# Two slots instead of seven for a comparison matrix in a graph network's scatter stage

## The chip, the cores and the metric

One core of a Trainium2 chip runs the whole program. The metric is device time in microseconds of one execution; lower is better. The engines are PE (TensorE), DVE (VectorE), ACT (ScalarE), POOL (GpSimd) and SP (SyncE, which here only issues DMAs).

## The reference

Four graph layers with residual and layer norm, over 6250 nodes of 256 features and 100000 edges sorted by destination:

```
x = layernorm(x + L0(x))   # relu([x, segment_sum(edge_weight * x[src], dst)] @ W + b)
x = layernorm(x + L1(x))   # two attention layers with a softmax over each node's incoming edges
x = layernorm(x + L2(x))   # segment_sum(edge_weight * (x @ W + b)[src], dst)
x = layernorm(x + L3(x))   # three normalised graph convolutions, edge gate from a small MLP
```

Only the first layer's sum, `segment_sum(edge_weight * x[src], dst)`, and a preparation that runs beside it matter for this change.

## The kernel before

`scatter_by_source` is the first large stage. The edges are cut in tiles of 128, and a loop runs over `RING` = 16 tiles an iteration, 49 iterations (784 tiles), each in two halves of `HALF` = 8 tiles. For each tile k of an iteration:

- DVE builds two 128x128 matrices by comparison: `onehots` (L1823, edge to destination lane) and `same_source` (L1825, from `source_row`, the sources of half an iteration broadcast to all lanes).
- PE multiplies them into `cross_bank` (L1751) and takes counts (L1757, which raises `crossed`); ACT copies the product out (L1709); PE multiplies it with the window of x (L1728, raises `multiplied`), ACT copies the result into `rows` (L1686), and POOL adds the rows to `support` in HBM by an indirect DMA (L1606).
- DVE may build tile k once PE has crossed tile k - 4.
- After each half DVE finds repeated sources in the other half's `source_row` (L1781), makes the scatter's index (L1795), and adds the histogram (L1835).

In the first pass a second, smaller job is woven in: edges of the list's tail that share destination and source are summed, five tiles an iteration. There are `NEAR` = 7 comparisons, r = 0 to 6. `compare(i, r)` on DVE (L1807) stands ahead of tile k = 2(r + 1) and writes a matrix of one to three blocks into `same_edge`, from `tail_row`. `add_same(i, r)` on PE (L1739) stands in step k = 2(r + 1), behind that step's cross and counts and the rows matmul of k - 1; it multiplies those blocks with `near_values` into `totals` and raises `same_used` with its last matmul. ACT copies the totals out once an iteration (L1697). In the profile each fp32 matmul counts as two.

SP's queue is a list written by hand. For each iteration it waits for the last comparison of the iteration before and loads `tail_row` (L1637), and then, for each half, it waits for PE and loads the window of x (L1655), writes zeros to the matrix of later stages (L1645), waits for `same_source` of the same half one iteration earlier and loads `source_row` (L1659), and writes zeros again. The first two lines of it:

```
sync.wait_ge(s.same_ready, i * NEAR + 1)
sync.dma_start(tail_row[:], g.key_row[...]...).then_inc(s.tail_loaded, 16)
```

`same_ready` starts at 1 and rises by one for each comparison.

Of the kernel before, what the change touches and what calls it, by code (L numbers as in the profile page):

```python
# [9 lines left out]
P = 128  # L10
# [17 lines left out]
NEAR = TAIL_BATCH + 2  # L28
# [58 lines left out]
def tiles_of(stack, nc):  # L87
    def sbuf(name, shape, dtype=FP32):
        return stack.enter_context(nc.sbuf_tensor(f"{name}_{nc.next_id()}", shape, dtype))

    def psum(name, shape=(P, 512), dtype=FP32):
        return stack.enter_context(nc.psum_tensor(f"{name}_{nc.next_id()}", list(shape), dtype))

    return sbuf, psum
# [1451 lines left out]
def scatter_by_source(nc, g, support, spare, scratch, zeros, histogram, first_pass):  # L1546
# [8 lines left out]
    with ExitStack() as stack:  # L1555
        sbuf, psum = tiles_of(stack, nc)
# [11 lines left out]
        if first_pass:  # L1568

            width = NEAR * P  # L1570
            tail_row = sbuf("tail_row", [P, width])
            same_edge = sbuf("same_edge", [P, NEAR, 3 * P])
            near_values = sbuf("near_values", [P, NEAR, 2])
            totals = psum("totals")[:, 0:2 * TAIL_BATCH].rearrange("p (t v) -> p t v", v=2)
        cross_bank = [psum(f"cross_bank{n}") for n in range(2)]
# [3 lines left out]
        with phase(nc, "kept", "x_loaded0", "x_loaded1", "row_loaded0", "row_loaded1", "own", "index_ready",  # L1579
# [97 lines left out]
            @block.scalar  # L1677
            def _(act):
                act.sem_inc(s.cross_copied, 2)
                act.sem_inc(s.rows_ready, 2)  # L1680

                def copy_rows(i, k):
                    act.wait_ge(s.multiplied, i * RING + (RING + k + 1))

                    act.wait_ge(scattered[k % HALF], i * 32 + 16 * (k // HALF + 2))
                    nc.scalar.copy(rows[:, k % HALF, :], rows_bank[k % 2][:, 0:g.features]).then_inc(s.rows_ready, 1)  # L1686

                def copy_near(i):

                    nc.scalar.copy(near_values[:], g.tail_pair[:, bass.ds(i * TAIL_BATCH, NEAR), :]  # L1690
                                   ).then_inc(s.near_ready, 1)

                def keep_totals(i):

                    act.wait_ge(s.same_used, i * NEAR + 2 * NEAR)
                    act.sem_inc(s.issued, 1)
                    nc.scalar.copy(g.matrix_value[:, bass.ds(i * TAIL_BATCH, TAIL_BATCH), :], totals  # L1697
                                   ).then_inc(s.near_ready, 1)

                if first_pass:  # L1700
                    copy_near(0)
                with act.Fori(0, g.tiles // RING) as i:
                    for k in range(RING):
                        if k % HALF == 0:
                            nc.scalar.copy(values[:, k // HALF, :, :],
                                           g.edge_values[:, bass.ds(i * RING + k, HALF), :]
                                           ).then_inc(s.values_ready, 1)
                        act.wait_ge(s.crossed, i * RING + (BUFS + k + 1))
                        nc.scalar.copy(cross[:, k % BUFS, :], cross_bank[k % 2][:, 0:P]).then_inc(s.cross_copied, 1)  # L1709
                        if k > 0:  # L1710
                            copy_rows(i, k - 1)
                    copy_rows(i, RING - 1)
                    if first_pass:
                        keep_totals(i)
                        copy_near(i + 1)

            @block.tensor
            def _(pe):
                pe.sem_inc(s.crossed, BUFS)
                pe.sem_inc(s.multiplied, RING)  # L1720

                def multiply(i, k):
                    if k % HALF == 0:
                        pe.wait_ge(x_loaded[k // HALF], i * 16 + 16)
                    pe.wait_ge(s.cross_copied, i * RING + (k + 3))

                    pe.wait_ge(s.rows_ready, i * RING + (k + 1))
                    nc.tensor.matmul(rows_bank[k % 2][:, 0:g.features], cross[:, k % BUFS, :],  # L1728
                                     x_window[:, k // HALF, :], start=True, stop=True).then_inc(s.multiplied, 1)

                def add_same(i, r):

                    low, high = max(1, r - 1), min(TAIL_BATCH, r + 1)
                    pe.wait_ge(s.same_ready, i * NEAR + (r + 2))
                    if r == 0:

                        pe.wait_ge(s.near_ready, i * 2 + 1)
                    for w in range(low, high + 1):
                        done = nc.tensor.matmul(totals[:, w - 1, :], same_edge[:, r, (w - low) * P:(w - low + 1) * P],  # L1739
                                                near_values[:, r, :], start=r == 0, stop=r == NEAR - 1)  # L1740
                    done.then_inc(s.same_used, 1)

                if first_pass:
                    pe.sem_inc(s.same_used, NEAR)
                with pe.Fori(0, g.tiles // RING) as i:
                    for k in range(RING):
                        b = k % BUFS
                        pe.wait_ge(s.matrices, i * RING + (RING + k + 1))

                        pe.wait_ge(s.cross_copied, i * RING + (k + 1))  # L1750
                        nc.tensor.matmul(cross_bank[k % 2][:, 0:P], onehots[:, b, :], same_source[:, b, :],  # L1751
                                         start=True, stop=True)
                        if k % HALF == 0:
                            pe.wait_ge(s.values_ready, i * 2 + (k // HALF + 1))

                            pe.wait_ge(s.counted, i * 2 + (k // HALF + 1))
                        nc.tensor.matmul(counts_bank[k // HALF][0:3, 0:P], values[:, k // HALF, k % HALF, :],  # L1757
                                         onehots[:, b, :], start=(k % HALF == 0), stop=(k % HALF == HALF - 1)
                                         ).then_inc(s.crossed, 1)
                        if k > 0:  # L1760
                            multiply(i, k - 1)
                        if first_pass and k % 2 == 0 and k > 0:
                            add_same(i, k // 2 - 1)
                    multiply(i, RING - 1)

            @block.vector
            def _(dve):
# [30 lines left out]
                def compare(i, r):  # L1798

                    low, high = max(1, r - 1), min(TAIL_BATCH, r + 1)  # L1800
                    if r == 0:
                        dve.wait_ge(s.tail_loaded, i * 16 + 16)

                    dve.wait_ge(s.same_used, i * NEAR + (r + 1))
                    if r == NEAR - 1:
                        dve.sem_inc(s.issued, 1)
                    nc.vector.tensor_scalar(same_edge[:, r, 0:(high - low + 1) * P], tail_row[:, low * P:(high + 1) * P],  # L1807
                                            g.tail_key[:, bass.ds(i * TAIL_BATCH + r, 1)], None, ALU.is_equal
                                            ).then_inc(s.same_ready, 1)

# [1620 lines left out]
```

## Time and profile before

| | us |
|---|---|
| three runs | 7431.15, 7448.35, 7461.19 |
| median | 7448.35 |
| the profiled execution's own time | 7431.15 |
| its span in the profile | 7429.4 |
| PE, DVE, ACT, POOL busy in the span | 6098.9, 3388.5, 1434.5, 5086.0 |
| the stage of the change, from its first tile to its last | 114 to 1815 |
| idle time of DVE's L1781 before `source_row` landed | 260.1 |

Busy times of engines overlap, so they don't add to the span. A share of busy time says little about one stage; what matters in the stage is which wait ends last in each iteration.

### The profile page before, as it was taken

The numbers are of one execution on the slowest core, as the hardware profiler recorded it, in microseconds if no ns is written. First come the engines' busy times: TensorE is split into PE (matmuls) and PEld (weight loads), VectorE is DVE, ScalarE is ACT, GpSimd is POOL, SyncE is SP. The second block draws the span as 40 slices with busy tenths as digits, with TensorE's granted clock in tenths as the row PEclk, the third lists the DMA queues.
The fourth block names the chain that finished last, engine by engine and source line by source line (L and its number), as shares of the span: only waits on it lengthen the run. The fifth ranks groups of instructions, "written<-read, shape, count | busy, mean of one in ns | idle before, by whom it ended". The sixth has DMA issues, their size and how long they took to land. (4 is left out here: it accounts for less than half of the span.)

```text
span 7429.4 us, 120663 instructions
## 1 busy us (share of the span) xinstructions
PE 6098.9 (82%) x30188; PEld 4301.1 (58%) x30188; DVE 3388.5 (46%) x13118; ACT 1434.5 (19%) x5010; POOL 5086.0 (68%) x4839
## 2 busy tenths in 40 slices
PE   3888778887744888877777769998899989998997
PEld 2555555555633555556666656666566656665565
DVE  4444444443534666655555543444233323333444
ACT  1333333332210222211222221111000100010001
POOL 3677777777765777757777757666577767767776
PEclk9777777777877999995555559999899999999998
DMA  8988778886423444433333339887799889979996
GB/s 270 213 176 187 165 165 180 169 170 131 142 73 89 117 116 116 116 89 85 84 78 83 81 100 315 284 283 224 256 318 303 272 287 318 303 250 313 309 309 219
DMA packets 752803, 1440.90 MB, mean 194 GB/s; under 512 B 155688, under 2 KB 483292, under 8 KB 749956
## 3 DMA queue, kind: packets, MB, share of 16 engines
q1 hardware_dynamic: 460276, 886.96, 35.5%
q0 software_dynamic: 289936, 523.75, 31.0%
q10 hardware_dynamic: 2304, 26.74, 0.9%
q8 instruction: 134, 2.20, 0.1%
q14 instruction: 153, 1.25, 0.1%
HBM read 1140.97 MB, written 295.98 MB: 193 GB/s over the span
## 5 line engine op out<-in xcount | busy, mean ns | idle before, releaser
L736 POOL DMA_INDIRECT rows<-gcn_rows,index x1632 | 1550.0, 950 | 660.0 <-issue 456.1
L1277 POOL DMA_INDIRECT rows<-gat_rows,index x1568 | 1503.3, 959 | 631.8 <-issue 455.7
L1606 POOL DMA_INDIRECT support<-rows,index x784 | 1215.5, 1550 | 503.7 <-issue 184.3
L832 PEld LDWEIGHTS bank<-onehots,rows 128*128 128x128 f32 x8704 | 1146.7, 194 | 603.4 <-issue 547.5
L832 PE MATMUL bank<-onehots,rows 128*128 128x128 f32 x8704 | 1183.6, 279 | 153.9 <-DMA rows<-gcn_rows,index 72.9
L1408 PE MATMUL bank<-onehots,rows 128*128 128x128 f32 (+1 forms) x4704 | 947.0, 338 | 321.0 <-DVE rows L1484 320.6
L1408 PEld LDWEIGHTS bank<-onehots,rows 128*128 128x128 f32 (+1 forms) x4704 | 720.0, 202 | 525.1 <-issue 319.6
L844 PE MATMUL dense_bank<-matrix,edge_space 128*128 128x512 f32 x1792 | 890.9, 618 | 0.0
L1751 PE MATMUL cross_bank<-same_source,onehots 128*128 128x128 f32 x1568 | 427.1, 362 | 382.8 <-DVE same_source L1825 382.8
L736 POOL DMA_INDIRECT rows<-norm,index x544 | 517.8, 952 | 281.9 <-issue 153.6
L844 PE MATMUL dense_bank<-alpha,edge_space 128*128 128x512 f32 x1344 | 672.6, 622 | 12.4 <-DVE acc L899 12.4
L1728 PE MATMUL rows_bank<-x_window,cross 128*128 128x256 f32 x1568 | 659.3, 514 | 0.0
L1751 PEld LDWEIGHTS cross_bank<-same_source,onehots 128*128 128x128 f32 x1568 | 333.4, 242 | 472.5 <-issue 341.7
L881 DVE TENSOR_SCALAR onehots<-iota,half_offset,edge_values 128x128 f32<-128x128 f32 x2176 | 589.4, 363 | 27.8 <-issue 8.8
L1823 DVE TENSOR_SCALAR onehots<-iota,half_offset 128x128 f32<-128x128 f32 x784 | 245.5, 313 | 457.0 <-PE counts_bank L1757 375.1
L844 PEld LDWEIGHTS dense_bank<-matrix,edge_space 128*128 128x128 f32 x1792 | 309.4, 192 | 239.1 <-issue 237.8
L1728 PEld LDWEIGHTS rows_bank<-x_window,cross 128*128 128x128 f32 x1568 | 284.1, 227 | 221.6 <-issue 215.4
L1686 ACT COPY rows<-rows_bank 128x256 f32<-128x256 f32 x784 | 292.0, 372 | 408.9 <-PE rows_bank L1728 397.8
L1479 DVE TENSOR_SCALAR onehots<-iota,half_offset 128x128 f32<-128x128 f32 x1568 | 360.9, 305 | 8.7
L1757 PE MATMUL counts_bank<-onehots,values 128*3 128x128 f32 x1568 | 359.0, 319 | 0.0
L1709 ACT COPY cross<-cross_bank 128x128 f32<-128x128 f32 x784 | 208.6, 266 | 776.1 <-PE counts_bank L1757 774.8
L844 PEld LDWEIGHTS dense_bank<-alpha,edge_space 128*128 128x128 f32 x1344 | 234.7, 193 | 196.6 <-issue 195.1
(305 smaller groups left out, 7265.6 us busy)
## 6 DMA issues: line engine op xcount, KB each, us to landing
matrix<-matrix SPq DMA_DIRECT2D x448, 512.0 KB
alpha<-matrix SPq DMA_DIRECT2D x336, 512.0 KB
matrix<-zeros SPq DMA_DIRECT2D x196, 512.0 KB
edge_space<-gcn_rows SPq DMA_DIRECT2D x588, 128.0 KB
dst_row<-in_dst_flat SPq DMA_DIRECT2D x100, 512.0 KB
source_row<-in_src_flat SPq DMA_DIRECT2D x99, 512.0 KB, 7.0
support<-zeros ACTq DMA_DIRECT2D x16, 1632.0 KB, 28.0
rows<-gcn_rows,index POOLq DMA_INDIRECT x1632
```

Of the source, the lines that this page charges most:

```text
L736: nc.gpsimd.indirect_dma_start(rows[:, k, :], None, table, bass.IndirectOffsetOnAxis(ap=index[:, k:k + 1], axis=0),).then_inc(gathered[k], 16)
L832: done = nc.tensor.matmul(by_chunk(banks[h])[:, c, :], rows[:, k, c * P:(c + 1) * P], onehots[:, k, :], start=first and c == 0, stop=final ...
L844: done = nc.tensor.matmul(dense_banks[c][:, 0:GROUP], table_rows[:, n, c * P:(c + 1) * P], matrix[n].rearrange("p (n v) -> p n v", v=2)[:, ...
L881: made = nc.vector.tensor_scalar(onehots[:, k, :], g.iota[:], g.half_offset[:, tile], weights[:, 0, tile], ALU.is_equal, ALU.mult)
L1277: nc.gpsimd.indirect_dma_start(rows[:, k, :], None, table, bass.IndirectOffsetOnAxis(ap=index[:, k:k + 1], axis=0),).then_inc(gathered[k], 16)
L1408: done = nc.tensor.matmul(to, left, onehots[:, k, :], start=first and c == 0, stop=final and c == chunks - 1)
L1479: made = nc.vector.tensor_scalar(onehots[:, k, :], g.iota[:], g.half_offset[:, bass.ds(i * RING + k, 1)], None, ALU.is_equal)
L1606: nc.gpsimd.indirect_dma_start(support[k % COPIES], bass.IndirectOffsetOnAxis(ap=index[:, k // HALF, k % HALF:k % HALF + 1], axis=0), rows ...
L1686: nc.scalar.copy(rows[:, k % HALF, :], rows_bank[k % 2][:, 0:g.features]).then_inc(s.rows_ready, 1)
L1728: nc.tensor.matmul(rows_bank[k % 2][:, 0:g.features], cross[:, k % BUFS, :], x_window[:, k // HALF, :], start=True, stop=True).then_inc(s. ...
L1751: nc.tensor.matmul(cross_bank[k % 2][:, 0:P], onehots[:, b, :], same_source[:, b, :], start=True, stop=True)
L1757: nc.tensor.matmul(counts_bank[k // HALF][0:3, 0:P], values[:, k // HALF, k % HALF, :], onehots[:, b, :], start=(k % HALF == 0), stop=(k % ...
```

## The change

`same_edge` has two slots in place of seven, and comparison r uses slot r % 2. As a slot is now used again within the iteration, the waits that guard it change: DVE's comparison r waits for the matmuls of comparison r - 2 of the same iteration (for r of 0 and 1, for all of the iteration before), where it waited for those of comparison r of the iteration before. The starting value of `same_used` goes from 7 to 2, and ACT's wait constant follows it, for the same condition.

```
-            same_edge = sbuf("same_edge", [P, NEAR, 3 * P])
+            same_edge = sbuf("same_edge", [P, 2, 3 * P])
...
-                    act.wait_ge(s.same_used, i * NEAR + 2 * NEAR)
+                    act.wait_ge(s.same_used, i * NEAR + (NEAR + 2))
...
-                        done = nc.tensor.matmul(totals[:, w - 1, :], same_edge[:, r, (w - low) * P:(w - low + 1) * P],
+                        done = nc.tensor.matmul(totals[:, w - 1, :], same_edge[:, r % 2, (w - low) * P:(w - low + 1) * P],
...
-                    pe.sem_inc(s.same_used, NEAR)
+                    pe.sem_inc(s.same_used, 2)
...
-                    dve.wait_ge(s.same_used, i * NEAR + (r + 1))
+                    dve.wait_ge(s.same_used, i * NEAR + max(2, r + 1))
...
-                    nc.vector.tensor_scalar(same_edge[:, r, 0:(high - low + 1) * P], tail_row[:, low * P:(high + 1) * P],
+                    nc.vector.tensor_scalar(same_edge[:, r % 2, 0:(high - low + 1) * P], tail_row[:, low * P:(high + 1) * P],
```

## Rows read from the trace of the kernel before

**Rows 1.** Windows: length, busy PE, PEld, DVE, ACT, POOL, clock, DMA share, GB/s.
```profile
114.00:1815.00 1701.00, 1397.01 (x6174) 929.51 (x6174) 781.07 (x3772) 526.64 (x1763) 1212.45 (x782) 0.77 0.83 178
```
**Rows 2.** Waits of SP's queue, 100 to 1830 us: total us, times, longest.
```profile
SPq L1637 <- DVE same_edge L1807: 1005.0, 48, 25.4
```
**Rows 3.** Waits of all engines, 100 to 1830 us.
```profile
DVE scrap L1781 <- DMA source_row<-in_src_flat: 260.1, 55, 12.7
```
**Rows 4.** Timeline of DVE, second half of an iteration: start us, us taken.
```profile
1037.62 0.51 DVE L1807 TENSOR_SCALAR same_edge<-tail_row,tail_key 128x256 f32<-128x256 f32 x1
...
1040.71 0.29 DVE L1823 TENSOR_SCALAR onehots<-iota,half_offset 128x128 f32<-128x128 f32 x1 [2.14 <-PE counts_bank L1757]
...
1041.18 0.51 DVE L1807 TENSOR_SCALAR same_edge<-tail_row,tail_key 128x128 f32<-128x128 f32 x1
...
1051.43 0.35 DVE L1781 SCALAR_TENSOR_TENSOR scrap<-source_row,edge_space,earlier 128x128 f32<-128x128 int32 x1 [5.82 <-DMA source_row<-in_src_flat]
```
**Rows 5.** Timeline of SP's queue, its loads for the next iteration.
```profile
1041.85 0.33 SPq L1637 DMA_DIRECT2D tail_row<-key_row  x1
...
1044.18 0.33 SPq L1659 DMA_DIRECT2D source_row<-in_src_flat  x1
...
1051.48 0.33 SPq L1655 DMA_DIRECT2D x_window<-in_x  x1
```
**Rows 6.** Timelines: comparison 6, add_same(4), in iterations 1 and 48; comparison 6 in 49.
```profile
132.91 0.28 DVE L1807 TENSOR_SCALAR same_edge<-tail_row,tail_key 128x128 f32<-128x128 f32 x1
...
135.31 0.85 PE L1739 MATMUL totals<-near_values,same_edge 128*128 128x2 f32 x6
...
1767.81 0.29 DVE L1807 TENSOR_SCALAR same_edge<-tail_row,tail_key 128x128 f32<-128x128 f32 x1
...
1770.26 0.87 PE L1739 MATMUL totals<-near_values,same_edge 128*128 128x2 f32 x6
...
1801.72 0.29 DVE L1807 TENSOR_SCALAR same_edge<-tail_row,tail_key 128x128 f32<-128x128 f32 x1
```
**Rows 7.** Timeline of DVE, first half of the same iteration.
```profile
1025.47 0.42 DVE L1807 TENSOR_SCALAR same_edge<-tail_row,tail_key 128x384 f32<-128x384 f32 x1
1026.91 0.28 DVE L1823 TENSOR_SCALAR onehots<-iota,half_offset 128x128 f32<-128x128 f32 x1 [1.02 <-PE counts_bank L1757]
...
1028.29 0.48 DVE L1823 TENSOR_SCALAR onehots<-iota,half_offset 128x128 f32<-128x128 f32 x1 [0.84 <-PE counts_bank L1757]
...
1034.14 0.28 DVE L1835 TENSOR_TENSOR histogram<-histogram,counts_bank 3x128 f32 x1 [2.13 <-PE counts_bank L1757]
```
**Rows 8.** Timeline of PE, the same iteration; ends are modelled.
```profile
1027.23 0.28 PE L1739 MATMUL totals<-near_values,same_edge 128*128 128x2 f32 x2
...
1038.15 1.28 PE L1739 MATMUL totals<-near_values,same_edge 128*128 128x2 f32 x6
1039.29 0.77 PE L1751 MATMUL cross_bank<-same_source,onehots 128*128 128x128 f32 x2
1039.99 0.59 PE L1757 MATMUL counts_bank<-onehots,values 128*3 128x128 f32 x2
...
1041.53 0.63 PE L1751 MATMUL cross_bank<-same_source,onehots 128*128 128x128 f32 x2
...
1043.56 0.73 PE L1739 MATMUL totals<-near_values,same_edge 128*128 128x2 f32 x6
1044.15 0.47 PE L1751 MATMUL cross_bank<-same_source,onehots 128*128 128x128 f32 x2
...
1045.40 0.38 PE L1751 MATMUL cross_bank<-same_source,onehots 128*128 128x128 f32 x2
...
1057.55 0.79 PE L1751 MATMUL cross_bank<-same_source,onehots 128*128 128x128 f32 x2 [6.25 <-DVE same_source L1825]
```
**Rows 9.** The tile view of source_row: its loads, issue to landing.
```profile
DMA to landing us min/median/max: 4.8/7.0/8.5
```
**Rows 10.** Groups by line and form, 100 to 1830 us: busy, mean ns, idle before.
```profile
L1606 POOL DMA_INDIRECT support<-rows,index x784 | 1215.5, 1550 | 503.7 <-issue 184.3 <-ACT rows L1686 163.6 <-DMA support<-rows,index 155.8
```

## The prediction, made before the changed kernel was run

> **What bounds the kernel now.** The diff touches one stage, so I first read the windows table cut at that stage's ends [rows 1]: it takes 1701 of 7429.4 us, no engine is full in it (PE 1397 us, POOL 1212, DVE 781), and PE's granted clock is 0.77, a mix of the full and the half level. The rest never touches `same_edge`. When every engine has gaps, a loop of waits sets the time, so I read SP's own waits next [rows 2]: SP stands 1005.0 us in 48 waits of L1637, the load of `tail_row`, until DVE has written `same_edge`. The code says which: `same_ready` reaches its value with compare(6), which DVE runs ahead of tile k = 14. Behind this wait, in SP's order, are `x_window` and `source_row` of the next iteration. DVE in turn waits 260.1 us for `source_row` [rows 3]. The two waits close a ring.
>
> One turn of it, around 1041 us. DVE starts compare(6) at 1041.18 [rows 4]; SP issues `tail_row` at 1041.85 and `source_row` at 1044.18 [rows 5]; DVE has idled 5.82 us when its first L1781 starts at 1051.43 on the landed row [rows 4]. Then come that index half, tile 0, PE's tiles, and compare(6) again, held by "PE is at most four tiles behind DVE". The first compare(6) starts at 132.91 and the last, the 49th, at 1801.72 [rows 6]: 1668.81 / 48 = 34.77 us a turn. Whatever delays compare(6) delays the turn, unless DVE's idle time on `source_row` is not really on the ring.
>
> **The change, part by part.** (1) `same_edge` shrinks from seven slots to two. No instruction is added or removed: 343 comparisons, 735 matmuls and all DMAs stay, and ACT's wait is the same condition with another constant. The freed memory is used by nothing. Price zero, gain zero.
>
> (2) DVE's wait before compare(r). Before, it wants the matmuls of r of the iteration before, long done (hardly any idle time stands before L1807, [rows 4, 7]). Now it wants add_same(r - 2) of the same iteration for r of 2 and more, and all seven of the last iteration for r of 0 and 1. PE runs add_same(r) in step k = 2(r + 1), after that step's cross and counts and after the rows matmul of k - 1; DVE runs compare(r) ahead of tile 2(r + 1), up to four tiles ahead. So DVE now waits for the end of PE's step k - 4 where it waited for its counts, and does so one comparison earlier. For r of 0 and 1 the matmuls asked for ended before DVE's idle wait on `source_row`: nothing.
>
> compare(2): starts at 1025.47, add_same(0) ends at 1027.23 + 0.28 = 1027.51 [rows 7, 8], so 2.2 us later with 0.13 us for the release. That release is read from counts of tile 9, 1039.99 + 0.59 = 1040.58, to DVE's start at 1040.71 [rows 4, 8]. Tile 6 then starts at about 1028.0 instead of 1026.91 and tile 7 at 1028.5 instead of 1028.29. Behind them wait the second index half and the histogram add, and the latter idles 2.13 us for PE anyway [rows 7]; that cover hides 0.2 us. Without it the 2.2 us would count: that is a rival below. compare(3) and (4) want adds from before the middle of the iteration: nothing. compare(5): starts at 1037.62, add_same(3) ends at 1038.15 + 1.28 = 1039.43 [rows 4, 8]: 1.9 us later, tile 12 with it. PE starts tile 12 only at 1045.40 [rows 8] and tile 13 waits for counts of tile 9 at 1040.71 in any case: hidden.
>
> compare(6): starts at 1041.18. add_same(4) ends at 1043.56 + 0.73 = 1044.29 [rows 4, 8]; with the release it starts at 1044.42, 3.24 us late. On DVE tiles 14 and 15 are behind it; a tile's two comparisons take about 0.5 us (1040.71 to 1041.18), so 14 is ready near 1045.2, before PE even starts tile 12, and 15 waits for counts of tile 11 as before: hidden. On SP `tail_row`, `x_window`, `source_row` and two writes of zeros are behind it: `source_row` goes out at 1047.4 instead of 1044.18. SP's next group (second half) goes at 1051.48 [rows 5], when PE's last rows matmul of the iteration releases it, and SP is free before that. Nothing hides the 3.24 us: DVE already idles 5.82 us for this very row. The idle time becomes 9 us, and PE, which waits for DVE's tile 0, starts later by as much.
>
> Over the first 48 iterations (the delay in the 49th has no load behind it) the distance from compare(6)'s start to add_same(4)'s end sums to 160.85 us, mean 3.35; the first is 136.16 - 132.91 = 3.25, the 48th 1771.13 - 1767.81 = 3.32 [rows 6]. With 0.13 for the release: 3.48 x 48 = 167 us.
>
> (3) The longer pause and PE's clock. The trace shows both levels: in one iteration the cross matmul pair of tile 10 takes 0.63 us and that of tile 12 takes 0.38, and a step takes 2.24 us (1039.29 to 1041.53) against 1.25 (1044.15 to 1045.40) [rows 8]. PE comes out of its present pause of 6.25 us at the half level already: the first cross pair takes 0.79 us [rows 8]. So a longer pause can't make the start slower; at worst it costs one more slow step, 1.0 us a turn or 48 us, and at best nothing. I take 0.2 us, 10 us in all, near the lower end for that reason. The Trainium skill (TensorE: Matmul & The Clock Gate, HAM oscillation) says that DMA waits between groups of matmuls bring the clock down, so that each group starts slow; by it the full 48 us might be due, and the sum would be 7646 us. The first matmuls after a pause bear it out, the length of the slow part less so.
>
> (4) The transfer itself. `source_row` lands 4.8 / 7.0 / 8.5 us after issue, minimum, median and maximum [rows 9]. It now leaves 3.5 us deeper into POOL's scatters, which take (1215.5 + 184.3) / 784 = 1.79 us each [rows 10] before as after. From -2.2 to +1.5 us a turn, -106 to +72 us; I take zero, as the neighbours in the queue are the same.
>
> Sum: 167 + 10 = 177 us on the profiled execution's own 7431 us (span 7429.4): 7608 us. The median of the three runs is 7448, 17 us above it, and a repeat may fall at either; I go half way, 7616 us. A measurement of this kernel tells from no change about 0.5%, 37 us.
>
> **The rivals.** *Two slots are enough* (no change): the ring could be slack because POOL and the DMA engines behind it are the true bound. For it: DMA share 0.83 [rows 1] and 155.8 us of POOL's idle time in waits for scatters to land [rows 10]. Against: POOL's own work is (1215.5 + 184.3 + 155.8) / 49 = 31.8 us a turn, under 34.77, and 163.6 us more it waits for ACT's rows, which come down the ring [rows 10]. Even if it were the bound, only a turn that stays at 34.77 absorbs all 3.48 us; the time would be 7431 to 7448 us, the profiled execution's or the median. The Trainium skill (Trainium Kernel Development and Optimization, Best Practices) advises to double-buffer in order to overlap transfers with compute; read as "two do", that gives this rival's time. Chance 5%.
>
> *The earlier compare counts too* (slower still): if compare(2)'s delay is not hidden by the histogram's wait, some 2.4 us more a turn pass on, 115 us: 7431 + 177 + 115 = 7723. Against: the histogram add behind these tiles waits 2.13 us for PE, so PE is the later of the two there, and DVE gives away 0.2 [rows 7]. It decides once DVE's delay at tile 7 exceeds those 2.13 us. Chance 7%.
>
> *The later transfer is quicker* (the other side): `tail_row`, zeros and `source_row` go out when more of the scatters have landed, and POOL's 155.8 us shrink with it. It gives a gain only from the point where issue to landing is under 7.0 - 3.5 = 3.5 us. At 3.0 us it would be 7431 - 24 = 7407 us. The shortest landing seen is 4.8 us [rows 9], where the change still costs (3.48 - 2.2) x 48 = 61 us (7492). Chance of a gain 3%; a smaller cut of the landing time belongs to the forecast's range.
>
> **How the numbers follow.** The forecast has 85%, the rivals 5, 7 and 3: so faster 0.03, same 0.05, slower 0.85 + 0.07 = 0.92. Low end: half of the transfer's possible gain, 7431 + 167 - 53 = 7545, set to 7550. High end: the full clock term and the median's offset, 7431 + 167 + 48 + 17 = 7663, set to 7665. Outside lie the rivals, 15%, and the outermost parts of the transfer's spread, under 2 in 10 together.
>
> **What would show it.** Right: L1807 now has idle time released by PE's L1739, mostly before comparison 6, near 3 us; idle time of L1781 on `source_row` rises from 260 to about 430 us; the distance between compare(6)s is near 38.3 us; issue to landing stays near 7 us; the stage is about 170 to 180 us longer and the rest the same within 10 us. PE's cross matmuls wait longer for DVE only at tile 0. Wrong would be a DVE idle time on `source_row` that shrinks as the wait on PE appears (then the ring was not the bound), new idle time of PE at tiles 4 to 14 (the earlier compares count), or a turn longer than 39.5 us (clock or transfer).

## The result, and the profile after

Two slots cost 2.5%: the ratio of the changed kernel to the one before is 1.0252, interval [1.0236, 1.0268]; medians 7642.0 and 7449.3 us. In a later repeat it was 1.0249 [1.0228, 1.0271], with a median of 7624.9 us. The forecast was 7616 us in a range of 7550 to 7665.

The profiled execution has a span of 7622.7 us, 193 longer than [rows 1]'s. First the windows table of the stage, with the same columns as there; the stage now ends near 2000 us.

```profile
114.00:2010.00 1896.00, 1394.61 (x6174) 925.98 (x6174) 780.72 (x3773) 526.75 (x1763) 1211.93 (x784) 0.75 0.75 160
```

Every engine does the same work in the same time, PE 1394.6 us against 1397.0; only the length grew. To compare like with like I cut both traces at the first operation of the next stage, a memset on DVE of the tile `one`: it starts at 1829.6 us before and 2014.6 after, 185 us of the 193. What follows takes 5599.8 and 5608.1 us; in eleven further profiles it took 5596 to 5622, so its 8 us can't be told from the spread between profiles.

The waits of the changed kernel, all engines and SP's queue (total us, times, longest), answer to [rows 2, 3, 10]:

```profile
PE cross_bank L1751 <- DVE same_source L1825: 569.8, 98, 82.2
DVE scrap L1781 <- DMA source_row<-in_src_flat: 440.1, 49, 12.9
POOL support L1606 <- ACT rows L1686: 399.5, 188, 20.4
DVE same_edge L1807 <- PE totals L1739: 349.9, 147, 3.9
DVE histogram L1835 <- PE counts_bank L1757: 113.4, 50, 3.6
DVE onehots L1823 <- PE counts_bank L1757: 40.7, 94, 0.7
```

```profile
SPq L1637 <- DVE same_edge L1807: 1367.8, 48, 32.4
```

There is a new row, L1807 waiting 349.9 us for PE's L1739, in three of the seven comparisons of each iteration (147 = 3 x 49). Before `source_row` DVE now idles 440.1 us, it was 260.1; SP's wait for the last comparison rose from 1005.0 to 1367.8; PE and, down the line, POOL (163.6 us before, [rows 10]) wait the more. The same view of before has, for PE and for two other waits of DVE:

```profile
PE cross_bank L1751 <- DVE same_source L1825: 382.8, 98, 81.8
DVE onehots L1823 <- PE counts_bank L1757: 375.1, 279, 2.8
DVE index L1795 <- DMA support<-rows,index: 55.4, 83, 3.0
```

The new wait is not itself the loss: DVE's waits for PE's counts before L1823 fell to 40.7 us, from 375.1.

One iteration, on DVE. First half (to set beside [rows 7]) and second half ([rows 4]):

```profile
1161.32 0.42 DVE L1807 TENSOR_SCALAR same_edge<-tail_row,tail_key 128x384 f32<-128x384 f32 x1 [1.99 <-PE totals L1739]
...
1167.80 0.28 DVE L1835 TENSOR_TENSOR histogram<-histogram,counts_bank 3x128 f32 x1 [1.81 <-PE counts_bank L1757]
...
1173.16 0.35 DVE L1807 TENSOR_SCALAR same_edge<-tail_row,tail_key 128x256 f32<-128x256 f32 x1 [1.68 <-PE totals L1739]
...
1174.30 0.29 DVE L1823 TENSOR_SCALAR onehots<-iota,half_offset 128x128 f32<-128x128 f32 x1 [0.33 <-PE counts_bank L1757]
...
1178.05 0.28 DVE L1807 TENSOR_SCALAR same_edge<-tail_row,tail_key 128x128 f32<-128x128 f32 x1 [3.21 <-PE totals L1739]
...
1188.55 0.35 DVE L1781 SCALAR_TENSOR_TENSOR scrap<-source_row,edge_space,earlier 128x128 f32<-128x128 int32 x1 [9.31 <-DMA source_row<-in_src_flat]
```

The releasing matmuls on PE, of comparison 4, and PE's first matmuls after the pause ([rows 8]):

```profile
1177.07 0.73 PE L1739 MATMUL totals<-near_values,same_edge 128*128 128x2 f32 x6
...
1194.38 0.79 PE L1751 MATMUL cross_bank<-same_source,onehots 128*128 128x128 f32 x2 [9.57 <-DVE same_source L1825]
```

And SP's queue ([rows 5]):

```profile
1178.50 0.33 SPq L1637 DMA_DIRECT2D tail_row<-key_row  x1
...
1180.85 0.34 SPq L1659 DMA_DIRECT2D source_row<-in_src_flat  x1
...
1184.98 0.33 SPq L1655 DMA_DIRECT2D x_window<-in_x  x1
```

Comparisons 2, 5 and 6 wait for PE, 1.99, 1.68 and 3.21 us here. The histogram add still idles 1.81 us for PE, and tile 13 still waits for its counts: the first two delays end there. The third reaches SP 0.45 us later, then `source_row`, and DVE's idle time of 9.31 us. `source_row` to its first reading takes 1188.55 - 1180.85 = 7.70 us. SP's next group leaves at 1184.98, while `source_row` is in flight; before, it left at 1051.48 as `source_row` landed [rows 4, 5]. Over 48 turns it leaves on average 4.9 us behind the issue of `source_row`, before 8.9.

Comparison 6, first and 49th, gives the turn (beside [rows 6]): (1990.30 - 136.93) / 48 = 38.61 us, before 34.77.

```profile
136.93 0.29 DVE L1807 TENSOR_SCALAR same_edge<-tail_row,tail_key 128x128 f32<-128x128 f32 x1 [3.23 <-PE totals L1739]
...
1990.30 0.28 DVE L1807 TENSOR_SCALAR same_edge<-tail_row,tail_key 128x128 f32<-128x128 f32 x1 [3.34 <-PE totals L1739]
```

### The profile page after: what moved, and what is told of

Read it like the earlier page. It is cut to its first block and busy times, and to the rows that moved or that the text cites. A ratio compares the mean times of both kernels' runs of the same rounds, so it can differ in the third digit from the quotient of the medians.

```text
span 7622.7 us, 120614 instructions
## 1 busy us (share of the span) xinstructions
PE 6092.7 (80%) x30188; PEld 4294.4 (56%) x30188; DVE 3383.4 (44%) x13118; ACT 1434.8 (19%) x5010; POOL 5078.8 (67%) x4839
## 5 line engine op out<-in xcount | busy, mean ns | idle before, releaser
L1781 DVE SCALAR_TENSOR_TENSOR scrap<-source_row,edge_space,earlier 128x128 f32<-128x128 int32 x792 | 224.6, 348 | 440.1 <-DMA source_row<-in_src_flat 440.1
L1479 DVE TENSOR_SCALAR onehots<-iota,half_offset 128x128 f32<-128x128 f32 x1568 | 361.9, 302 | 8.8
```

Source lines behind the costliest of these rows:

```text
L1479: made = nc.vector.tensor_scalar(onehots[:, k, :], g.iota[:], g.half_offset[:, bass.ds(i * RING + k, 1)], None, ALU.is_equal)
```

## The experiments

A ratio is to the kernel before on the same chip. Times from one event to another that are called means or averages are over 48 turns, taken from the timelines of DVE, PE and SP's queue in the profile of each kernel; the first reading of `source_row` is the start of DVE's first L1781 on it.

**One wait alone, the last.** Seven slots; only comparison 6 gets the wait that two slots would give it.

```
-                    dve.wait_ge(s.same_used, i * NEAR + (r + 1))
+                    dve.wait_ge(s.same_used, i * NEAR + (NEAR + r - 1 if r == 6 else r + 1))
```

> Seven slots as before, but comparison 6 alone waits for the matmuls of comparison 4, as two slots would make it. Ring theory (comparison 6 holds back the load of source_row): all of the loss, 180 to 195 us over the kernel before, DVE's idle time on source_row near 440 us. Rival (the earlier comparisons' waits carry part of it): less than 150 us. Rival (the smaller tile itself or where tiles come to lie): no loss at all.

Measured: 7629.8 us, ratio 1.0260 [1.0234, 1.0287]. Its two waits on DVE:

```profile
DVE scrap L1781 <- DMA source_row<-in_src_flat: 442.1, 49, 12.9
...
DVE same_edge L1807 <- PE totals L1739: 160.8, 49, 3.9
```

With 49 waits in place of 147 the whole loss is there. The tile has its old size here, so size and place have no part in it.

**The other waits alone.** Seven slots; comparisons 2 to 5 get theirs.

```
+                    dve.wait_ge(s.same_used, i * NEAR + (NEAR + r - 1 if 2 <= r <= 5 else r + 1))
```

> Seven slots as before, but comparisons 2 to 5 wait for the matmuls of the comparison two before, and comparison 6 does not. Ring theory: 0 to 15 us over the kernel before, although DVE shows some 180 us of idle time before L1807, because DVE then waits less for the counts and the histogram add still waits for PE. Rival (earlier comparisons count): 40 us or more.

Measured: 7447.5 us, ratio 0.9998 [0.9983, 1.0013].

```profile
DVE scrap L1781 <- DMA source_row<-in_src_flat: 250.3, 52, 12.8
DVE onehots L1823 <- PE counts_bank L1757: 209.1, 186, 2.8
...
DVE same_edge L1807 <- PE totals L1739: 171.0, 98, 2.9
DVE histogram L1835 <- PE counts_bank L1757: 105.1, 50, 3.6
```

171.0 us of new idle time on DVE, as much as the last wait shows by itself, and it costs nothing: DVE waits 166 us less for counts in exchange (375.1 to 209.1), and the histogram add still waits for PE.

**Three slots.**

```
-            same_edge = sbuf("same_edge", [P, 2, 3 * P])
+            same_edge = sbuf("same_edge", [P, 3, 3 * P])
...
-                    dve.wait_ge(s.same_used, i * NEAR + max(2, r + 1))
+                    dve.wait_ge(s.same_used, i * NEAR + max(3, r + 1))
```

(and 3 for 2 at the other places.)

> Three slots. Comparison 6 now waits for the matmuls of comparison 3, which in the kernel before ended 0.3 to 2.7 us before comparison 6 started at the earliest. Ring theory: within 10 us of the kernel before. Rival (any reuse of a slot within the iteration costs): between the two kernels, 60 us or more over the kernel before.

Measured: 7448.3 us, ratio 0.9999 [0.9981, 1.0018]. The view of `same_edge` shows no wait for L1739 at all. In the kernel before add_same(3) ends 1.2 to 1.9 us ahead of comparison 6, a narrower spread than the 0.3 to 2.7 us of the expectation. Four of the seven slots were free to give away; the fifth is the one that costs.

**One slot.** The same edit with 1, and `same_edge[:, 0, ...]`.

> One slot. Comparison 6 waits for the matmuls of comparison 5. In the trace of the kernel before they end 1047.06 - 1041.18 = 5.9 us after comparison 6 starts, with 0.26 us of release 6.1 us a turn, against 3.6 with two slots. Ring theory: about 6.1 x 48 = 295 us over the kernel before, and up to 60 us more if tile 14 now comes too late for PE. Rival (the loss is a fixed cost of reuse): near 193 us as with two slots.

Measured: 7924.5 us, ratio 1.0663 [1.0617, 1.0709], so 477 to 494 us: the sign and the order are the ring's, the size is beyond the 295 to 355 that I expected. The windows row of its stage and two waits:

```profile
114.00:2290.00 2176.00, 1495.67 (x6154) 973.29 (x6154) 771.73 (x3749) 524.23 (x1754) 1202.19 (x779) 0.69 0.64 139
```

```profile
DVE same_edge L1807 <- PE totals L1739: 801.2, 245, 4.8
...
DVE histogram L1835 <- PE counts_bank L1757: 1.1, 1, 1.1
```

The turn is 44.77 us, 10.0 over the kernel before, of which 6.1 were expected. Those 6.1 rest on one turn: the mean distance from comparison 6 to the end of add_same(5), in the kernel before, is 6.93 us, with the release 7.2. Most of what is left lies on PE: from its first cross matmul of the iteration to the end of add_same(5) it took 25.69 us before and 28.62 with one slot, 2.9 more. The transfer adds 0.33 us, and the way from the first reading of `source_row` to PE's first matmul gives back 0.5 (6.12 to 5.60). Two things bear on the 2.9 us. PE's busy time for the same matmuls rose by 99 us (1495.7 against 1397.0), some 2 us a turn, at a granted clock of 0.69 against 0.77. And the histogram add waits for PE once in place of 50 times: here the cover under which the earlier comparisons hid is used up. How the 2.9 us divide between slower matmuls and waits for DVE is not shown.

**Holding SP's second group.** Two slots; SP waits ahead of the second half's first load for `source_row` to be landed and read.

```
                         sync.wait_ge(s.multiplied, i * RING + HALF * (h + 1))
+                        if h == 1:
+                            sync.wait_ge(s.own, i * 4 + 1)
```

> Two slots as in the changed kernel, and SP holds its group of loads for the second half until source_row of the first half has landed and been read once (a wait on the first index step). In the changed kernel this group goes out while source_row is in flight, in the kernel before only as it lands. If that overlap is what lengthened issue to landing from 7.2 to 7.5 us on average, it falls back to 7.2 and the time is some 16 us under the changed kernel, 7625 us. If not, landing stays at 7.5 and the time within 5 us of it.

Measured: 7628.9 us, ratio 1.0245 [1.0226, 1.0265]. Issue to landing, in the view of `source_row`, of the changed kernel and of this one:

```profile
DMA to landing us min/median/max: 4.0/7.5/8.3
```

```profile
DMA to landing us min/median/max: 4.4/7.2/8.3
```

From issue to first reading I find 7.21 us before and 7.54 after; comparisons 2 to 5 alone and three slots have 7.18 and 7.21, the last wait alone and one slot 7.55 and 7.54, this kernel 7.32. So the hold takes back 0.22 of the 0.33 us. But its turn is 38.82 us, not under 38.61, and the ratio doesn't tell it from the changed kernel's. Both again:

> The changed kernel once more, beside the next one on the same chip, to see the 16 us between them if they are there. 7625 to 7645 us, ratio to the kernel before 1.023 to 1.027; mean from issue of source_row to its first reading 7.5 us.

> Two slots with SP's second group held until source_row has landed, once more. If the overlap of the two groups costs 0.3 us a turn, 10 to 16 us under the kernel beside it; if the hold gives it back elsewhere, as the turn of its first profile says (38.82 against 38.61 us), within 5 us of it.

Measured: 7624.9 us, 1.0249 [1.0228, 1.0271], and 7628.4 us, 1.0240 [1.0216, 1.0264]; means from issue to first reading 7.49 and 7.33, turns 38.62 and 38.69. The transfer is quicker by 0.16 us with the hold and the turn is not. That the overlap lengthens the transfer, by half to two thirds of the 0.33 us, is shown; that it costs time in the end is not, and where the rest of the 0.33 us comes from stays open.

**Zeros behind source_row.** Two slots; in each half both writes of zeros go behind `source_row`.

```
-                        zero(i, 2 * h)
...
+                        zero(i, 2 * h)
                         zero(i, 2 * h + 1)
```

> Two slots, and in each half SP issues source_row ahead of the first write of zeros. Ring theory: source_row is issued 0.5 us sooner and no longer shares the DMA engines with 512 KB ahead of it (about 1.5 us at the 330 GB/s of busy stretches), so the turn is 1 to 2 us shorter, 50 to 95 us under the changed kernel. Rival (another engine bounds the turn): no change against it.

Measured: 7538.5 us, ratio 1.0128 [1.0108, 1.0147], 1.24 points under the changed kernel, 92 us.

```profile
DMA to landing us min/median/max: 4.0/5.7/7.0
```

```profile
DVE scrap L1781 <- DMA source_row<-in_src_flat: 330.4, 49, 10.7
```

The load leaves 0.5 us sooner after comparison 6 (mean 2.18 us against 2.68) and is read 1.6 us sooner after its issue (5.90 against 7.54): 2.1 us a turn, and the turn falls by 2.1, to 36.52. This is the ring from its other side: not only a delay of `source_row` but a gain passes through whole.

**tail_row behind the first half's group**, so that SP's wait for comparison 6 no longer stands ahead of `source_row`; with two slots and with seven.

```
                 def loads(i):
-                    tail(i)
...
                         zero(i, 2 * h + 1)
+                        if h == 0:
+                            tail(i)
```

> Two slots, and SP loads tail_row behind the first half's group instead of ahead of it, so that source_row no longer waits for comparison 6. Ring theory: DVE's idle time on source_row goes from 440 us to under 50; the turn falls to what POOL needs with its scatters, 32 to 33 us, or to DVE and PE's own ring: 7310 to 7380 us, faster than both kernels. Rival (the ring was a symptom, POOL or DMA the bound): 7430 or more.

> Seven slots as before, with the same move of tail_row. Ring theory: the same time as with two slots within 30 us, since what the second slot's wait delays (comparison 6) now only holds back tail_row, which comparison 0 wants 9 us later: 7300 to 7370 us. Rival (two slots cost by themselves): 100 us or more between the two.

Measured: two slots 7391.6 us, ratio 0.9931 [0.9911, 0.9950]; seven slots 7406.8 us, 0.9944 [0.9924, 0.9964]. Waits with two slots, the line numbers of DVE one higher:

```profile
DVE same_edge L1808 <- PE totals L1740: 336.9, 147, 3.9
...
DVE index L1796 <- DMA support<-rows,index: 293.0, 96, 6.6
POOL support L1606 <- DMA support<-rows,index: 237.5, 356, 3.9
...
DVE scrap L1782 <- DMA source_row<-in_src_flat: 68.5, 48, 5.8
```

Comparisons wait for PE as long as in the changed kernel, 336.9 us, and two slots are no slower than seven. Together with the last wait alone and the other waits alone, this puts the price of two slots on comparison 6 standing ahead of `source_row` in SP's queue. (The turn now has another bound, so this pair by itself says only that two slots cost nothing in this order.) Both kernels gain less than I expected (7310 to 7380 and 7300 to 7370 us): the wait for `source_row` went from 440.1 to 68.5 us, but DVE's index step now waits 293.0 us for POOL's scatters to land, where it waited 55.4 in the kernel before; the turn is 33.9 us.

**Both moves with two slots**, to see whether the rest of `source_row`'s wait is worth anything.

> Two slots, tail_row behind the first half's group, and both writes of zeros of a half behind its source_row. If what bounds the turn with tail_row moved is the landing of POOL's scatters, source_row coming 1 us sooner gains nothing: within 15 us of 7392 us. If the first index step still waited for source_row for a part of the turn (69 us in all), up to 60 us less.

Measured: 7381.3 us, ratio 0.9915 [0.9898, 0.9931].

```profile
DVE index L1796 <- DMA support<-rows,index: 352.3, 97, 7.8
```

DVE's wait for `source_row` fell by a further 64 us, to 4.8, and the index step's rose by 59: nearly all of it turned into the other wait. It has the lowest median of the study, 0.85% under the kernel before, with two slots, though its interval overlaps that of the kernel with `tail_row` alone moved.

## Why the prediction was right, and where its sum was off

The stage and its ring: right. Comparison 6 alone brings the loss (1.0260), the load order that takes it out of the ring removes it, and a gain on `source_row` passes as a loss does.

(1) Size and place of the tile, nothing: right, by the seven-slot kernel with one wait and by three slots.

(2) Comparisons 2 and 5 hidden: right (0.9998), in the way foretold: the histogram add still waits for PE, 113.4 us. The rival of the earlier comparison needed more delay than two slots give; with one slot its condition is met, the histogram add waits for PE once in place of 50 times, and the 2.9 us on PE may hold its share.

Comparison 6: mean distance 3.35 us, right. The release was taken as 0.13 us from a wait on counts; the wait on L1739 ends 0.25 to 0.26 us after those matmuls' modelled end (1178.05 - 1177.80 above). That term is 3.61 x 48 = 173 us, not 167.

(3) The clock term, 10 us: near in size, but by another route. The prediction read one turn of before, with a pause of 6.25 us, and took it that PE comes out of every pause at the half level. From PE's first cross matmul of an iteration to the end of add_same(4) it took 22.11 us on average before and 22.41 after, 0.30 a turn, some 15 us in all. The difference lies in five of the 48 turns of before, in which the pause was only 1.2 us; there the first pair took 0.48 us and the stretch 19.29 us on average. In the other 43 turns before, 38 of them with a first pair of 0.79 us, it was 22.44 us, as much as the 22.41 after, where the shortest pause is 4.3 us. One of the five:

```profile
534.37 0.48 PE L1751 MATMUL cross_bank<-same_source,onehots 128*128 128x128 f32 x2 [1.18 <-DVE same_source L1825]
```

Windows of nine us that begin at such a start (columns as in [rows 1]) show the granted clock as 1.00 after this pause of 1.18 us and 0.64 after the pause of 6.25 us, both in the kernel before, and as 0.62 after the pause of 9.57 us in the changed kernel:

```profile
534.00:543.00 9.00, 8.63 (x49) 5.92 (x49) 6.49 (x33) 3.84 (x13) 5.73 (x5) 1.00 1.05 262
1057.50:1066.50 9.00, 8.95 (x35) 5.79 (x35) 5.49 (x28) 2.65 (x9) 6.07 (x5) 0.64 0.67 122
```

```profile
1194.00:1203.00 9.00, 8.62 (x32) 5.46 (x32) 5.49 (x27) 2.45 (x8) 3.14 (x2) 0.62 0.44 93
```

So beside those 43 turns the longer pauses cost nothing, as argued; what was lost are the few turns that started fast and stayed so. Repeats bear this out: comparisons 2 to 5 alone and three slots have three and one such turns and means of 22.24 and 22.34 us, the repeat of two slots and the last wait alone have none, and 22.44 and 22.55. The Trainium skill (TensorE: Matmul & The Clock Gate, HAM oscillation) has each group of matmuls start slow after a DMA wait; this trace agrees in 38 of the 43 turns with the longer pauses and not in those five. The 7646 us that I worked out from it, one more slow step in every turn, were near the measured 7642 for another reason.

(4) The transfer, taken as zero: mis-sized. From issue to first reading it went from 7.21 to 7.54 us, 0.33 a turn, 16 us over 48; the reason given, that the neighbours in the queue are the same, missed that SP's second group is now in flight beside it, which makes 0.16 to 0.22 of it; the rest is open. This was inside the bounds I kept for it. Sum with the measured terms: 173 + 16 + 15 = 204, less 0.4 us a turn between the first reading of `source_row` and PE's first matmul (6.12 to 5.72), 19 us, which no term of the sum foresaw, makes 185; the turn's own change is (38.61 - 34.77) x 48 = 184. Why that way got shorter is not shown; DVE's wait in it for POOL's scatters to land is 0.48 us a turn in both. So the near agreement of the sum with the measured turn is in part luck: the three terms that it put too low, the release, the clock and the transfer (6 + 5 + 16 us), are for the most part cancelled by this one, which it did not have.

The rest: the median came out 26 us above the forecast. In the repeat it was 9 us above. Missing were these 7 us (184 against 177), the half of the distance from profiled run to median that I did not count (8 to 9), and some 10 us in what follows the stage or between runs, less than the spread of either.

The rival that two slots are enough, for which the Trainium skill's advice to double-buffer (Trainium Kernel Development and Optimization, Best Practices) stood: it is false in this order of loads and true in the other. With `tail_row` behind `source_row` two slots are no slower than seven, 0.9931 and 0.9944 with overlapping intervals. The rival of the quicker transfer: the transfer became slower (7.21 to 7.54 us). What it foretold for POOL came, a shorter wait for scatters to land, 96.4 us against 155.8 [rows 10], but not its consequence.

## What to carry to other kernels

Before taking slots away, find who waits for the writer, not only whether the writer has idle time: DVE took on 171 us of waiting without loss in two comparisons and the kernel lost 2.5% by 161 us in a third, because a DMA queue stood behind that one. Count for each slot number which earlier use the last writer must wait for; from seven to three nothing changed, the step from three to two cost the whole 2.5%, and one slot costs 4.1 points more. If a load stands behind such a wait only by the order of the queue, moving the load is worth more than the slots, until the next wait (here the scatters' landing) takes over. And read the sizes over all turns: the 5.9 us expected of the one-slot kernel and PE's slow start were each read from one turn, but the mean is 6.93 us, and in five of 48 turns PE started fast and came 3 us sooner through the same matmuls.

## What the runs showed of the hardware beyond expectation

Where the second of two groups of loads in one queue left 3.2 to 5.1 us behind the issue of `source_row` (means of four kernels), `source_row` took 7.49 to 7.55 us to its first reading; where it left 8.6 to 9.8 us behind (five kernels), 7.18 to 7.33. A 512 KB write of zeros ahead of the load in the queue cost 1.6 us (7.54 to 5.90 when it was moved behind, in both halves). With one slot the granted clock was 0.69 against 0.77, and the same matmuls kept PE busy 99 us longer. After a pause of 1.2 us PE went on at a granted clock of 1.00, after pauses of 6.25 and 9.57 us at 0.64 and 0.62 (means of nine us). Between pauses of 2.0 to 7.7 us (43 turns before) and of 4.3 to 10.0 us (48 turns after) the same stretch of matmuls took as long, 22.44 and 22.41 us.
